# Two cross attentions: where the first batch's sum and value blocks stand among the second batch's turned scores

### What does this kernel compute?

```python
Q = _split_heads(q @ Wq.T + bq)          # 2 x 16 x 512 x 8
K = _split_heads(k @ Wk.T + bk)          # 2 x 16 x 77 x 8
V = _split_heads(v @ Wv.T + bv)
scores = jnp.einsum('bhqd,bhkd->bhqk', Q, K) / SCALE
m = jnp.max(scores, axis=-1, keepdims=True)
exp_scores = jnp.exp(scores - m)
attn = exp_scores / (jnp.sum(exp_scores, axis=-1, keepdims=True) + 1e-09)
out = jnp.einsum('bhqk,bhkd->bhqd', attn, V)
out = out.transpose(0, 2, 1, 3).reshape(B, S, H * dk)
x = x + out @ Wo.T + bo                  # then the layernorm of the next part
```

### What was edited?

The calls `values(0, 1)` and `values(0, 2)` move up from between the second batch's `scores`, to stand right behind `values(0, 0)`; the twelve `scores` of the second batch then follow without a break. `values(1, 1)` moves from ahead of the two `output_half(0, ...)` to behind them. No instruction is added or taken away, and ScalarE and VectorE keep their order.

```diff
                     for j in range(CB):
                         max_transpose(1, j)
-                    values(0, 0)
+                    for c in range(3):
+                        values(0, c)
                     for c in range(3):
                         for g in range(G):
                             scores(1, c, g)
-                        if c < 2:
-                            values(0, c + 1)
                     values(1, 0)
-                    values(1, 1)
                     output_half(0, 0)
                     output_half(0, 1)
+                    values(1, 1)
                     values(1, 2)
```

### Where does the old version spend its time?

One profiled execution on the slowest core, in us unless ns is written; L12 is line 12 of the kernel. 1 busy time (PEld: TensorE's weight loads), 2 busy tenths in 40 slices (PEclk: granted clock), 3 DMA queues, 4 the chain that ended last, 5 costly groups with the idle time before them and its releaser, 6 DMA issues.

```text
span 385.6 us, 5615 instructions
## 1 busy us (share of the span) xinstructions
PE 346.6 (90%) x2112; PEld 203.8 (53%) x2112; DVE 267.1 (69%) x693; ACT 144.6 (37%) x285; POOL 62.8 (16%) x72
## 2 busy tenths in 40 slices
PE   7866886998999999999999989999999999998890
PEld 2645554845664353445458755555535334546690
DVE  3347999797766454877975566887885178867865
ACT  0476771303532456045420234113216520348450
POOL 3400939000013000110000110000130001422401
PEclk9898999659999999999999999999999999799996
DMA  7700000000000000000000030000000000000000
GB/s 266 256 3 0 3 0 2 0 0 0 2 3 27 0 2 3 0 0 0 3 0 2 0 110 2 2 3 2 0 2 0 2 1 2 0 0 3 0 29 27
DMA packets 5070, 7.25 MB, mean 19 GB/s; under 512 B 1331, under 2 KB 3891, under 8 KB 4915
## 3 DMA queue, kind: packets, MB, share of 16 engines
q1 hardware_dynamic: 5043, 6.89, 5.4%
HBM read 6.36 MB, written 0.52 MB: 18 GB/s over the span
## 4 chain that ended last, share of the span: by engine, by line
PE 62%; DVE 24%; issue 6%; ACT 4%; POOL 1%; DMA 1%; POOLq 0%; DVEq 0%; ACTq 0%
DVE Mx L1381 8%; PE ps L582 4%; PE ps L735 4%; PE ps L737 4%; PE ps L760 3%; PE ps L563 3%; PE ps L950 3%; PE ps L828 3%; PE ps L595 3%; PE ps L325 2%; PE ps L599 2%; PE ps L852 2%; DVE st L1326 2%; PE ps L499 2%; DVE mxp L1467 2%
## 5 line engine op out<-in xcount | busy, mean ns | idle before, releaser
L1863 POOL TENSOR_TENSOR rstd<-veps,half 128x4 f32<-128x4 f32 x14 | 14.2, 1014 | 235.3 <-DVE veps L1331 220.9
L325 PE MATMUL ps<-half 128*128 128x512 bf16 x172 | 48.5, 415 | 1.1 <-POOL xnT L1897 1.1
L1381 DVE TENSOR_REDUCE Mx<-ps 128x4 f32<-128x1024 f32 x32 | 36.7, 1213 | 7.6 <-PE ps L430 7.6
L1467 DVE TENSOR_REDUCE mxp<-ps 128x8 f32<-128x616 f32 x32 | 24.6, 796 | 13.5 <-PE ps L563 13.5
L325 PEld LDWEIGHTS ps<-half 128*128 128x128 bf16 x172 | 18.3, 112 | 25.3 <-issue 13.5
L1039 ACT ACTIVATE xnT<-ps 128x512 f32<-128x512 f32 x10 | 6.0, 598 | 60.7 <-PE ps L331 60.7
L430 PE MATMUL ps<-bd,Qp 128*128 128x512 f32 x64 | 22.9, 457 | 6.4 <-ACT Qp L1079 3.3
L563 PE MATMUL ps<-Kbd,Qh_f 32*128 32x308 f32 x128 | 22.1, 456 | 0.8 <-DVE mxp L1467 0.6
L582 PE MATMUL ps<-Qh_f,Kbd 32*103 32x512 f32 x96 | 22.3, 624 | 0.3
L1685 DVE TENSOR_TENSOR big<-ps,Wtab 128x512 f32<-128x512 f32 x32 | 19.8, 680 | 1.2 <-PE ps L828 1.2
L1188 ACT ACTIVATE aux<-ps 103x512 f32<-103x512 f32 x32 | 16.8, 599 | 9.1 <-PE ps L583 9.1
(11 more groups left out here) (335 smaller groups left out, 724.5 us busy)
## 6 DMA issues: line engine op xcount, KB each, us to landing
wm_sb<-wm_dram SPq DMA_DIRECT2D x1, 1728.0 KB, 7.7
wm_sb<-w_dram SPq DMA_DIRECT2D x2, 512.0 KB, 4.1
cst<-consts_dram SPq DMA_DIRECT2D x1, 640.0 KB, 3.9
x_tm<-x_dram SPq DMA_DIRECT2D x2, 256.0 KB, 4.0
rowsb<-rows_dram SPq DMA_DIRECT2D x1, 512.0 KB, 5.7
wb_sb<-wb_dram SPq DMA_DIRECT2D x1, 512.0 KB
out_dram<-aux SPq DMA_DIRECT2D x2, 256.0 KB, 2.3
wr_sb<-wr_dram SPq DMA_DIRECT2D x1, 320.0 KB, 6.8
```

What stands on the lines that cost most here:

```text
L325: mm(ps[:, bank, 0:cols], const16[:, 0:P], const16[:, 0:cols], start=True, stop=True)
L1381: V.tensor_reduce(Mx[:, j, b, 4 * g:4 * g + 4], ps[:, pair:pair + 2, :].rearrange("p v (h n) -> p (v h) n", n=NS), AXX, ALU.max).then_inc( ...
L1467: V.tensor_reduce(mxp[:, b, j, 64 * u:64 * u + 64:HD].rearrange("p (v h) -> p v h", v=2), ps[:, bank:bank + 2, 0:4 * NC].rearrange("p v (h ...
```

### How long did it take before?

| | |
|---|---|
| time, median of 3 runs (lowest, highest) | 386.12 us (385.22, 391.24) |
| the profiled execution's own time, its span | 387.42 us, 385.6 us |
| busy: TensorE, VectorE, ScalarE | 346.6 us (90%), 267.1 us (69%), 144.6 us (37%) |
| chain that ended last: TensorE, VectorE, ScalarE | 62%, 24%, 4% |
| mean granted TensorE clock | 0.953 of full speed |

### What was predicted before the run?

TensorE was taken to bound the stretch. Last values about 1.8 us later, of which about 1.5 and 1.3 us pass on in the two cross attentions, less some regained, gave +2.4 us: 388.5 us, between 386.7 and 390.6.

### Faster or slower?

New time over old: 1.0112, so slower.

The changed kernel takes 390.19 us (median; 388.63 to 391.72) beside 386.17 us for the kernel before, a ratio of 1.0112 with a 95% interval of 1.0057 to 1.0167: 2.2 to 6.5 us slower, and within 2%. The ratio compares the chip's faster state alone and so leaves out one run of the kernel before, of 391.24 us. Its profiled execution took 389.74 us, with a span of 387.9 us.

What follows compares the result with a forecast made beforehand.

Steps and rivals of the forecast that it cites:

- ScalarE's pace on the uncovered scores: Second batch's twelve scores: eight each wait for the exponential four calls earlier, at 2.06/4 = 0.515 us each.
- the scores' term: Second batch's scores standing alone: predicted to last 6.3 us, where they took about 4.2 us.
- a lone last score: End of the second batch's twelve scores: an estimated 0.9 us for the last score.
- breaks between the other blocks: TensorE's other blocks in the cross attention: predicted to lose some 0.3 us of breaks, taken off the delay.
- The rival: From the put-back experiment: ScalarE's late start costs the time, so the stage falls to about 16.7 us; no chance given.
- How much of it passes on: Output matmul behind the fixed fillers: about 1.5 us of delay passes on in the first cross attention, 1.3 in the second.
- what is regained further on: Later output matmuls that waited for VectorE: some of the delay is regained there; no separate size given.
- the earlier division: VectorE's division of the first batch: predicted to buy nothing, as the output matmuls that follow come at nearly the old time.
- The far risk: Thinner TensorE work could cost granted clock, some 8 us more; no chance of its own given.

### Why was the prediction right, and which term was too small?

The main cause: the change takes the value blocks away from between the second batch's scores, and TensorE then waits, score by score, for ScalarE to empty one of four banks. The twelve scores last 6.75 us instead of 4.18 us, and the stage from the first sums of a cross attention to the fillers 18.55 us instead of 16.25 us. With the value blocks alone moved the scores last 6.76 us and the kernel is 1.02% slower (0.60 to 1.44%); with only the output matmuls moved the three blocks of scores take 1.29, 1.58 and 1.30 us as before and the time does not change (ratio 1.0002, 0.9967 to 1.0037).

The prediction was 388.5 us, between 386.7 and 390.6, which is 2.4 us more than before, with ScalarE's pace on the uncovered scores as the cause. The measured 390.19 us is 4.0 us more and lies near the upper end of that range. The mechanism was right and one term of the sum too small; that the median still fell inside the range is in part luck, since the measured interval (2.2 to 6.5 us) reaches beyond it.

- **What sets the pace.** The prediction said that ScalarE's 0.515 us per exponential sets the pace of the uncovered scores. It does: ScalarE runs twelve exponentials in 6.1 us (149.46 to 155.56) without idle time. With each exponential cut to half its columns the scores fell to 5.69 us, so it is not TensorE's own time for scores one after the other. The prediction did not see that the round trip (from the start of a score through its exponential to the next score in that bank) lies just under that pace: it is 1.36 + 0.65 = 2.01 us beside 2.04 us for four exponentials. At half the exponential a block still took 1.80 us, beside 2.02 us with the full one and 1.30 us with values behind it. Halving the exponential regained 1.06 of the lost 2.57 us, no more.
- **The size of the scores' term.** The sum was 1.3 us for the first block, 8 x 0.515 us for ScalarE's pace and 0.9 us for a lone last score, 6.3 us. The trace has 1.36 us to the first exponential, 4.08 us for eight of them, and 1.31 us from the end of the eighth (153.54) to the next sums (154.85). The estimate of 0.9 us for a lone last score is the mis-sized term, by 0.4 us. The 0.3 us that the sum took off again, for breaks between the other blocks, was right (2.57 us lost in the scores, 2.30 us in the whole stage). So the last values end 2.30 us later and not 1.8 us.
- **Why a lone score is dear.** Four scores of a block stand on four row groups of 32 and, when all four banks are free, run at the same time: 1.30 us for the block. Their closing matmuls (line L583) then start together (148.64 to 148.65 us). The last score, alone, takes 1.26 us from 153.59 us to the next sums, hardly less than four together. When each waits for its own bank, those of the second block start 0.49 us apart (150.65, 151.14, 151.63, 152.11) and overlap less, and with equal counts and equal means the busy time of the two score lines (L582 and L583) rose by 4.1 and 4.7 us. The Trainium skill, "TensorE: Matmul & The Clock Gate", section "Why this matters for your kernels", says that matmuls over few rows run concurrently when each sits in its own row group, and that a single one is no faster than a full one. The trace agrees: one L583 matmul takes 0.79 us and three of them started together 0.81 us, and an L582 matmul over 32 rows has a median of 587 ns beside 592 ns for one over 128 rows in the next part.
- **Banks alone do not give overlap.** The Trainium skill, "Perfetto Trace Analysis", section "Matmuls", advises rotating independent matmul groups through different PSUM banks so that emptying one overlaps the next group's matmuls. The scores rotate through four banks in both orders; the trace shows that this is not enough here, with 2.02 us for a block of scores that another follows at once and 1.30 us for one with a block of values behind it.
- **The rival, that ScalarE's idle time is the cost.** With one block of values put back between the first and the second block of scores, ScalarE's idle time ahead of the exponentials fell from 4.97 to 3.27 us, but the two blocks of scores that still followed each other took 2.02 and 2.72 us and the stage fell only by 0.58 us, from 18.55 to 17.97 us. It is the adjacency that costs, not the late start.
- **How much of it passes on.** The prediction took its 1.8 us less the 0.17 and 0.36 us by which the output matmul had waited behind the fixed fillers for VectorE; that gives 1.63 and 1.44 us, and it wrote 1.5 and 1.3 us. The weight load of that matmul is 1.76 and 1.57 us later, because the stage's loss was larger. The slack was larger too: of the stage's 2.30 and 2.31 us, 0.54 and 0.74 us are taken up, since before the weight load had stood idle for 0.66 and 0.86 us there until VectorE was done. The sum took off another 0.4 us for what is regained further on; it is 0.1 us in each cross attention, which leaves 1.66 and 1.48 us at the start of the next part, 3.14 us together, where it had 2.4 us. The measured 2.2 to 6.5 us holds both, so the time itself does not tell them apart; the trace does.
- **What the earlier division buys.** The first batch's division starts 3.2 us earlier from the first sums, and the prediction said that it buys nothing. The residual update comes even 0.59 us later (15.15 us from the first sums, 14.56 before). But in the traces the moved output matmuls do help, which the prediction did not single out: with the value blocks alone moved the next part starts another 0.65 and 0.84 us later, because VectorE's second division then has to wait for a late residual. The times, 389.99 us without that move and 390.19 us with it, do not show it.
- **What stays open.** The summed delay is 3.14 us and the middle of the measured interval 4.3 us. The interval does not exclude either, and whether there is anything beyond the 3.14 us is not settled; beside the 31 later runs of the kernel before (median 386.39 us) the changed kernel's median is 3.8 us higher. The other kernels support the delays of the traces: with one block of values put back they add up to 1.95 us and the time is 0.57% (2.2 us) higher, with half the exponential to 1.00 us and with only the output matmuls moved to 0.64 us, and neither time differs from before clear of noise. With the value blocks alone moved it is 4.63 us, and the time is 1.02% (3.9 us) higher. The far risk that the prediction named, a loss of granted clock in the thinned scores, did not come: the clock is 1.00 throughout both cross attentions (142 to 166 and 300 to 326 us) in both traces, and its price of 8 us rested on no row. A larger number of banks was not tried.

### What carries over to other kernels?

When a producer engine rotates through a few banks that another engine empties, count the round trip: put independent work of the producer between its blocks, so that block and work together last at least as long as the round trip and as the consumer's time for a block, or the consumer's pace and latency become the producer's. Here 1.30 us of scores and 1.86 us of values stood against about 2.0 us of each; how little work would still do was not tried. Letting an off-path engine start earlier (VectorE's division, by 3.2 us) bought nothing here by itself, because the next step it waits for stands later in the bound engine's order. Judge such a move by the time from block to block, not by idle time: the scores lost 2.57 us in each cross attention, and TensorE's idle time on them grew only by 1.3 us in both together.

### What did the runs show of the hardware that was not expected?

- The two halves of an edit did not add up. The output matmuls moved alone made a wait of 1.43 us on VectorE and no gain in time; moved together with the value blocks they found the division long done and in the traces won back 0.65 and 0.84 us of the delay.
- Identical code ahead of the change ended anywhere from 138.78 to 143.33 us (first sums, six executions of six kernels that do not differ up to there). The earliest of them had spent 17.1 us of that time at a granted clock of 0.50, the 1.2 GHz level, the latest 27.3 us and the other four 20.5 to 23.9 us. In the last part of the kernel before the granted clock stood at 0.50 from 332 to 338.8 us, some 6.8 us; after the change it stood there for some 3.4 us, from 336.2 to 339.6 us. In both, TensorE had been busy for 3.5 of 4 us in a stretch a few microseconds ahead (326 to 330 us and 330 to 334 us) with the clock still at 1.00, so that stretch does not tell the longer drop from the shorter. The spread of 4.55 us is larger than the effect of 3.14 us, and only distances from a common point in the trace show the effect cleanly.
